# Graph attention: ScalarE makes the fp16 cast of the small-slope terms, VectorE subtracts it at the end of a head

## The chip, the cores and the metric

The kernel runs on one core of a Trainium2 chip. The metric is the device time of the whole program in microseconds (us). TensorE does the matmuls into PSUM, VectorE and ScalarE do the elementwise work, GpSimd the indirect transfers, and SyncE's queue starts the plain DMAs. In the rows they are PE, DVE, ACT, POOL and SP.

## What is computed

A graph attention layer (2048 tokens, 512 features, 16 heads of 32) is followed by an expert FFN with top-1 routing. The change is in the attention:

```
seq = (x @ W_seq).reshape(N, H, DH)                       # N = 2048, H = 16, DH = 32
scores = leaky_relu(score1[:, :, None] + score2[:, None, :], 0.2)
scores = scores + (1.0 - adj)[None] * MASK_VAL            # adj: 2048 x 2048, zeros and ones
attn = softmax(scores)
hidden = einsum('hij,jhd->ihd', attn, seq)
```

The exponential of a leaky ReLU has two branches, each a product of a factor of i and a factor of j. So the softmax-weighted sum is made of two matmuls with 0/1 matrices: over the edges where the score is positive (full slope), and over the other edges (slope 0.2). The values (32 and a column of ones, C = 33) are scaled by the factor of j. These scaled values are called terms here.

## The kernel before

**Stages.** The profile's first 97 us prepare x, the weights and the transposed adjacency. The 16 heads of the attention follow, from 97 to 554 us, then the output projection with the router, and from 662 us the 19 blocks of the experts.

**A head.** The 2048 source tokens are 16 tiles of 128 (j = 0 to 15), the 2048 target tokens 16 tiles as well, in four groups of four.

- ScalarE writes for each j a row tile `gm[j]` (128x2048) that says where the score is positive (L809). For 3 of the 16 j in even heads (4, 9, 13) and 4 in odd heads (4, 7, 10, 13) VectorE does it (L1076). Ahead of j = 5, and in heads 3, 7, 11 and 15 ahead of j = 11 too, ScalarE and then VectorE also split a chunk of expert weights (L796, L1053).
- VectorE masks two tiles at a time with the adjacency (L1088, or L1084 and L1086 for the pairs 4, 5 and 10, 11). These eight steps are called masks 0 to 7.
- TensorE starts a head with 192 matmuls of the small-slope terms with the plain adjacency (L1478). Then come, for each j, 16 pairs of matmuls (L1465 with the full-slope terms, L1466 with the small-slope terms) that wait for the mask of j. The last four j are done group by group, so that a group's sums end early.
- After masks 0 and 1 of head h VectorE reads the sums of head h - 1 out of PSUM, group by group (L1038, L1039), and combines them after masks 2 and 3.

**The terms.** In head h VectorE makes the terms of head h + 1 in six steps (`make_bd`), two of them behind each of masks 4, 5 and 6: the small-slope product `bw2` in fp32 (L1015), its fp16 cast (L1018), the rest of it as a second fp16 term (L1021), and the full-slope product, which is split into three bf16 terms (L1023, L1026, L1029). The semaphore `bd_chain` counts the steps. TensorE waits for three of them at a head's start and for all six behind the 192 matmuls:

```
pe.wait_ge(bd_chain, BD_STEPS * h + 3)
...
pe.wait_ge(bd_chain, BD_STEPS * (h + 1))
```

**What sets the order.** Each engine works through its own list in order, and semaphores tie the lists. There is one `gm` for all heads: a row of head h + 1 can be written when TensorE is through with that row of head h (`g_used`). So ScalarE runs ahead of VectorE by up to a head, and VectorE ahead of TensorE by a few masks.

Of the kernel before, what the change touches and what calls it, by code (L numbers as in the profile page):

```python
# [20 lines left out]
def gat_moe_kernel(nc, x, adj, w_seq, a1, a2, w_out, b_out, router_w, w1, b1, w2, b2, out):  # L21
# [4 lines left out]
    ALU = mybir.AluOpType  # L26
    ACT = mybir.ActivationFunctionType
# [4 lines left out]
    P = 128  # L32
    N, D = x.shape
    DH = a1.shape[0]
    H = D // DH
    NT = N // P
    KC = D // P
    C = DH + 1
# [22 lines left out]
    TG = 2  # L61
    TPG = NT // TG
    PAIRS = H // 2
    BD_STEPS = 6
    GROUPS = 4
    GT = NT // GROUPS
    TAIL_J = 4
# [42 lines left out]
    with ctx:  # L110
# [3 lines left out]
        def sb(name, shape, dt, offset=None):  # L114
            size = {fp32: 4, i32: 4, fp16: 2, bf16: 2, u8: 1, i8: 1}[dt]
            for n in shape[1:]:
                size *= n
            if offset is None:
                offset = at[0]
                at[0] += (size + 31) // 32 * 32  # L120
            return nc.alloc_sbuf_tensor_at(name, shape, dt, offset=offset)
# [32 lines left out]
        fac_b = sb("fac_b", [P, NT, H], fp32)  # L154
# [11 lines left out]
        bda = [sb(f"bda{b}", [P, NT, QB, C], fp32) for b in range(2)]  # L166
        bda_top = [t[:, :, :, :].bitcast(bf16).rearrange("p t q (c k) -> p t q c k", k=2)[:, :, :, :, 1] for t in bda]
        bdt = [sb(f"bdt{b}", [P, NT, QD, C], fp16) for b in range(2)]
        bw2 = sb("bw2", [P, NT, C], fp32)
# [165 lines left out]
        def sem(name):  # L335
            return ctx.enter_context(nc.semaphore(name))
# [19 lines left out]
        factors, top_mm, factors_act = sem("factors"), sem("top_mm"), sem("factors_act")  # L356
        s1_stored, turned_mm, turned_read = sem("s1_stored"), sem("turned_mm"), sem("turned_read")
        s1_loaded = [sem(f"s1_loaded{b}") for b in range(2)]
        bd_chain = sem("bd_chain")
        ones_col = sem("ones_col")  # L360
        pre_loaded = [sem(f"pre_loaded{b}") for b in range(2)]
        pre_hi, pre_lo = sem("pre_hi"), sem("pre_lo")
# [366 lines left out]
        def _(act):  # L729
# [63 lines left out]
            def split_hi(g):  # L793
                act.wait_ge(pre_loaded[g % 2], 16 * (g // 2 + 1))
                at_least(act, pre_stored[g % 2], 32 * (g // 2))
                act.activation(pre_hl[g % 2][:, 0, :], stage[g % 2][:, :], ACT.Copy, scale=SCALE).then_inc(pre_hi, 1)  # L796

            for h in range(H):
                act.wait_ge(s1_loaded[h % 2], 16 * (h // 2 + TG))
                for j in range(NT):  # L800
                    if j in PRE_AT and PRE_AT.index(j) < len(PRE_OF[h]):
                        split_hi(PRE_OF[h][PRE_AT.index(j)])
                    if h == H - 1 and j == NT // 2:
                        act.wait_ge(wo_loaded, 16)
                        act.activation(wo_hi[:, :, :], wo_f[:, :, :], ACT.Copy, scale=SCALE).then_inc(whi_done, 1)
                    if j in ON_DVE[h % 2]:
                        continue
                    at_least(act, g_used, NT * (h - 1) + j + 1)
                    act.activation(gm[j], s1row[h % 2][:, :], ACT.Relu, bias=steep_bias[:, j, h:h + 1], scale=STEEP).then_inc(step_ready, 1)  # L809

            def chunk_hi(c):

# [87 lines left out]
        def _(dve):  # L900
# [109 lines left out]
            def make_bd(h, b, k):  # L1010

                done = BD_STEPS * h
                v = vext[:, :, h, :]
                if k == 0:
                    dve.tensor_tensor(bw2[:, :, :], v, fac_d[:, :, h:h + 1].to_broadcast([P, NT, C]), ALU.mult).then_inc(bd_chain, 1)  # L1015
                elif k == 1:
                    dve.wait_ge(bd_chain, done + 1)
                    dve.tensor_copy(bdt[b][:, :, 0, :], bw2[:, :, :]).then_inc(bd_chain, 1)  # L1018
                elif k == 2:
                    dve.wait_ge(bd_chain, done + 2)  # L1020
                    dve.tensor_tensor(bdt[b][:, :, 1, :], bw2[:, :, :], bdt[b][:, :, 0, :], ALU.subtract).then_inc(bd_chain, 1)  # L1021
                elif k == 3:
                    dve.tensor_tensor(bda[b][:, :, 0, :], v, fac_b[:, :, h:h + 1].to_broadcast([P, NT, C]), ALU.mult).then_inc(bd_chain, 1)  # L1023
                elif k == 4:
                    dve.wait_ge(bd_chain, done + 4)
                    dve.tensor_tensor(bda[b][:, :, 1, :], bda[b][:, :, 0, :], bda_top[b][:, :, 0, :], ALU.subtract).then_inc(bd_chain, 1)  # L1026
                else:
                    dve.wait_ge(bd_chain, done + 5)
                    dve.tensor_tensor(bda_top[b][:, :, 2, :], bda[b][:, :, 1, :], bda_top[b][:, :, 1, :], ALU.subtract).then_inc(bd_chain, 1)  # L1029

            def read_group(h, g):

# [32 lines left out]
            def head(h, first, last):  # L1065
                hh = h % 2
                dve.wait_ge(s1_loaded[hh], 16 * (h // 2 + TG))
                made_dve, made_act = STEPS_DVE[h], STEPS_ACT[h]
                for jp in range(NT // 2):
                    for j in (2 * jp, 2 * jp + 1):  # L1070
                        if j in PRE_AT and PRE_AT.index(j) < len(PRE_OF[h]):
                            split_lo(PRE_OF[h][PRE_AT.index(j)])
                        if j in ON_DVE[hh]:
                            if not first:
                                dve.wait_ge(g_used, NT * (h - 1) + j + 1)
                            dve.tensor_scalar(gm[j], s1row[hh][:, :], neg_s2[:, j, h:h + 1], SEVEN_BITS, ALU.is_gt, ALU.mult).then_inc(on_dve, 1)  # L1076
                            made_dve += 1
                        else:
                            made_act += 1
                    at_least(dve, on_dve, made_dve)  # L1080
                    dve.wait_ge(step_ready, made_act)
                    pair, edges = two_rows(gm_all, 2 * jp), two_rows(adj8, 2 * jp)
                    if 2 * jp in OTHERS:
                        dve.tensor_tensor(pair, pair, edges, ALU.bitwise_and).then_inc(pair_masked, 1)  # L1084
                        dve.wait_ge(pair_masked, len(OTHERS) // 2 * h + OTHERS.index(2 * jp) // 2 + 1)
                        dve.tensor_tensor(two_rows(others_all, OTHERS.index(2 * jp)), pair, edges, ALU.bitwise_xor).then_inc(g_ready, 2)  # L1086
                    else:
                        dve.tensor_tensor(pair, pair, edges, ALU.bitwise_and).then_inc(g_ready, 2)  # L1088
                    if not first and jp == 1:
                        for g in range(GROUPS):  # L1090
                            read_group(h - 1, g)
                    if not first and jp in (2, 3):
                        combine(h - 1, jp - 2)
                    if not last and 4 <= jp < 4 + BD_STEPS // 2:
                        k = 2 * (jp - 4)
                        if k == 0 and not first:
                            dve.wait_ge(g_used, NT * h)
                        make_bd(h + 1, 1 - hh, k)
                        make_bd(h + 1, 1 - hh, k + 1)

            for k in range(3):
                make_bd(0, 0, k)
            dve.wait_ge(factors_act, 3)
            for k in range(3, BD_STEPS):
                make_bd(0, 0, k)
            chain(dve, factors, dve.tensor_scalar(fac_r[:, :, :], fac_r[:, :, :], -1.0 / DSCALE, None, ALU.mult), 10)
            for h in range(H):
# [284 lines left out]
        def _(pe):  # L1392
# [76 lines left out]
            def head(h, b, first):  # L1469
                src_a = bda_top[b].rearrange("p t q c -> p t (q c)")  # L1470
                src_t = bdt[b][:, :, :, :].rearrange("p t q c -> p t (q c)")
                pe.wait_ge(bd_chain, BD_STEPS * h + 3)
                for g in range(GROUPS):
                    if not first:
                        pe.wait_ge(group_read, GROUPS * (h - 1) + g + 1)
                    for it in range(g * GT, (g + 1) * GT):
                        for j in BY_SUM:
                            pe.matmul(sums[:, it, WB:WB + WD], adj8[:, j, it * P:(it + 1) * P].bitcast(fp8), src_t[:, j, :],  # L1478
                                      start=(j == 0 and it % 2 == 0), stop=False, skip_group_check=True)
                pe.wait_ge(bd_chain, BD_STEPS * (h + 1))  # L1480
                for j in range(NT - TAIL_J):
                    pe.wait_ge(g_ready, NT * h + j + 1)
                    for g in range(GROUPS):
                        ins = masked(j, g, src_a, src_t)
                    ins.then_inc(g_used, 1)
                for g in range(GROUPS):
                    for j in range(NT - TAIL_J, NT):
                        if g == 0:
                            pe.wait_ge(g_ready, NT * h + j + 1)
                        ins = masked(j, g, src_a, src_t)  # L1490
                        if g == GROUPS - 1:
                            ins.then_inc(g_used, 1)
                    if g < GROUPS - 1:
                        ins.then_inc(group_done, 1)
# [133 lines left out]
```

## Time and profile before

| what | value |
|---|---|
| time, median of 3 runs | 1085.86 us (1083.16 to 1089.44) |
| the profiled execution: time | 1084.46 us |
| the profiled execution: span from first to last instruction | 1082.7 us |
| granted TensorE clock, mean over the span | 0.972 |
| TensorE matmul busy | 989.7 us (91%) |
| VectorE busy | 753.1 us (70%) |
| ScalarE busy | 686.1 us (63%) |
| GpSimd busy | 78.7 us (7%) |
| share of the chain that ended last | PE 53%, DVE 3% |

The shares are means over stages with different limits. VectorE and ScalarE are busy at nine tenths and more in the first half of the span and at a quarter in the second, where the experts keep TensorE alone busy. The times below are counted from the span's start. A row of windows has the window's ends and length, then for PE, PEld (weight loads), DVE, ACT and POOL the busy time with the number of instructions in brackets, then the granted TensorE clock, the DMA share and GB/s. A row of waits says who waited for whom, the total, the times and the longest.

### The profile page before, as it was taken

Reading aid. Unit: us, or ns where it says so; the run is one execution under the profiler, and the core shown is the slowest. Engines: PE = TensorE matmul, PEld = TensorE weight load, DVE = VectorE, ACT = ScalarE, POOL = GpSimd, SP = SyncE. Lnnn points to the kernel's source line nnn. Section 1 sums busy time; section 2 is a strip of 40 time slices with the busy share of each in tenths; the row PEclk is TensorE's granted clock in tenths of the full one; section 3 lists DMA queues with packets and bytes.
Section 4 is the critical chain, followed back from the end, with each engine's and each line's share of the span. In section 5 each row is a group of like instructions: output and inputs, shape, how many; then the busy total and the mean of one; then the engine's idle time right before and its main releaser. Section 6 shows DMA issues by size and latency. Waiting matters only on the chain.

```text
span 1082.7 us, 38341 instructions
## 1 busy us (share of the span) xinstructions
PE 989.7 (91%) x17326; PEld 824.7 (76%) x17326; DVE 753.1 (70%) x1154; ACT 686.1 (63%) x767; POOL 78.7 (7%) x96
## 2 busy tenths in 40 slices
PE   4997789999998999899979966999999999999996
PEld 2566689999998999898966655677767776777674
DVE  6996799999999999999999976443323332333232
ACT  5896999999998999889738762333322332233221
POOL 6220000000000000000000002121000100110000
PEclk9999999999999999999989966999999999999998
DMA  8784323533353334543146768761000103663700
GB/s 302 248 308 106 137 85 131 179 122 120 119 178 139 119 120 145 172 159 120 42 167 242 270 194 320 285 236 41 21 21 21 41 22 111 241 264 123 315 11 21
DMA packets 49399, 162.88 MB, mean 150 GB/s; under 512 B 14994, under 2 KB 15250, under 8 KB 41300
## 3 DMA queue, kind: packets, MB, share of 16 engines
q1 hardware_dynamic: 43876, 141.80, 36.3%
q0 software_dynamic: 5360, 18.63, 4.8%
q8 instruction: 136, 2.23, 0.9%
q14 instruction: 27, 0.22, 0.1%
HBM read 117.54 MB, written 42.88 MB: 148 GB/s over the span
## 4 chain that ended last, share of the span: by engine, by line
PE 53%; DVE 3%; issue 2%; DMA 1%; ACT 0%; POOL 0%; DVEq 0%; POOLq 0%; ACTq 0%
PE psum L1586 18%; PE psum L1598 17%; PE psum L1465 5%; PE psum L1530 4%; PE psum L1466 3%; PE psum L1478 2%; PE psum L1538 1%; PE psum L1566 1%; PE psum L1511 1%; PE psum L1519 1%; DMA out_dram<-y_sb,to_now 0%; DMA xg<-x_dram,from_now 0%; PE psum L1528 0%; DVE lo_hot L1263 0%; DVE gm L1088 0%
## 5 line engine op out<-in xcount | busy, mean ns | idle before, releaser
L809 ACT ACTIVATE gm<-s1row,steep_bias 128x2048 int8<-128x2048 f32 x200 | 382.0, 1988 | 19.4 <-PE psum L1466 17.5
L1465 PE MATMUL psum<-bda,gm 128*128 128x99 bf16 x4096 | 322.8, 209 | 23.1 <-DVE gm L1088 14.4
L1465 PEld LDWEIGHTS psum<-bda,gm 128*128 128x128 fp8e4 x4096 | 317.5, 97 | 27.0 <-DVE gm L1088 16.1
L1466 PE MATMUL psum<-bdt,gm 128*128 128x66 f16 x3072 | 244.5, 194 | 5.4 <-issue 5.3
L1466 PEld LDWEIGHTS psum<-bdt,gm 128*128 128x128 fp8e4 x3072 | 238.3, 98 | 0.4 <-issue 0.4
L1586 PEld LDWEIGHTS psum<-xgT,wall 128*128 128x128 f16 x3648 | 207.6, 98 | 5.7 <-issue 1.4
L1586 PE MATMUL psum<-xgT,wall 128*128 128x128 f16 x3648 | 209.2, 221 | 1.2 <-DVE wall L1128 1.2
L886 ACT ACTIVATE hid<-psum,b_all 128x128 f32<-128x128 f32 x304 | 86.9, 368 | 192.7 <-PE psum L1586 192.6
L1598 PE MATMUL psum<-wall,hidT 128*128 128x512 f16 x912 | 202.9, 379 | 0.0
L1598 PEld LDWEIGHTS psum<-wall,hidT 128*128 128x128 f16 x912 | 87.5, 98 | 99.1
L1088 DVE TENSOR_TENSOR gm<-gm,adj 128x1024 int32<-128x1024 int32 x96 | 114.7, 1221 | 10.4 <-ACT gm L809 7.5
L1327 DVE SCALAR_TENSOR_TENSOR y_sb<-psum,b_all 128x512 f32<-128x512 f32 x19 | 13.1, 692 | 152.1 <-PE psum L1598 152.1
L1478 PE MATMUL psum<-bdt,adj 128*128 128x66 f16 x3072 | 102.2, 195 | 10.5 <-DVE bdt L1021 5.4
L1478 PEld LDWEIGHTS psum<-bdt,adj 128*128 128x128 fp8e4 x3072 | 100.0, 98 | 11.6 <-issue 11.6
L1377 DVE TENSOR_SCALAR hidT<-hid 128x512 f16<-128x512 f32 x76 | 32.6, 429 | 107.4 <-ACT hid L886 107.4
L1466 PE MATMUL psum<-bdt,others 128*128 128x66 f16 x1024 | 84.1, 195 | 0.0
L1466 PEld LDWEIGHTS psum<-bdt,others 128*128 128x128 fp8e4 x1024 | 80.6, 98 | 4.4 <-issue 4.4
L867 ACT ACTIVATE xgT<-psum 128x1024 f16<-128x1024 f16 x19 | 19.4, 1023 | 88.9 <-PE psum L1566 88.9
L1076 DVE TENSOR_SCALAR gm<-s1row,neg_s 128x2048 int8<-128x2048 f32 x56 | 71.7, 1281 | 0.0
L1379 DVE SCALAR_TENSOR_TENSOR hidT<-hid,hidT 128x512 f16<-128x512 f32 x76 | 52.6, 692 | 2.6
L1053 DVE SCALAR_TENSOR_TENSOR pre_hl<-stage,pre_hl 128x2048 f16<-128x2048 f32 x20 | 45.8, 2288 | 2.6 <-ACT pre_hl L796 2.6
L721 POOL DMA_INDIRECT out_dram<-y_sb,to_now x19 | 18.8, 989 | 337.9 <-DVE to_now L1285 314.6
(228 smaller groups left out, 1113.6 us busy)
## 6 DMA issues: line engine op xcount, KB each, us to landing
wall<-wsp SPq DMA_DIRECT2D x16, 2048.0 KB, 12.1
stage<-in_L_ffn_w_dram SPq DMA_DIRECT2D x28, 1024.0 KB, 7.6
wsp<-pre_hl SPq DMA_DIRECT2D x40, 512.0 KB, 3.5
adj_in<-in_adj_dram SPq DMA_DIRECT2D x16, 1024.0 KB, 5.0
s1row<-s_dram SPq DMA_DIRECT2D x14, 1024.0 KB, 4.9
wsp<-wall SPq DMA_DIRECT2D x16, 512.0 KB, 7.5
x_in<-in_x_dram SPq DMA_DIRECT2D x16, 256.0 KB, 5.4
px<-in_x_dram SPq DMA_DIRECT2D x16, 256.0 KB, 3.0
```

The lines of the kernel that those rows point to most:

```text
L809: act.activation(gm[j], s1row[h % 2][:, :], ACT.Relu, bias=steep_bias[:, j, h:h + 1], scale=STEEP).then_inc(step_ready, 1)
L886: act.activation(hid[g % 2][:, q, :], bank[g][:, q * P:(q + 1) * P], ACT.Gelu_apprx_tanh, bias=b1_now[:, f:f + 1], scale=UNSCALE).then_inc ...
L1053: dve.scalar_tensor_tensor(pre_hl[g % 2][:, 1, :], stage[g % 2][:, :], SCALE, pre_hl[g % 2][:, 0, :], ALU.mult, ALU.subtract).then_inc(pre ...
L1076: dve.tensor_scalar(gm[j], s1row[hh][:, :], neg_s2[:, j, h:h + 1], SEVEN_BITS, ALU.is_gt, ALU.mult).then_inc(on_dve, 1)
L1088: dve.tensor_tensor(pair, pair, edges, ALU.bitwise_and).then_inc(g_ready, 2)
L1379: dve.scalar_tensor_tensor(hidT[:, 1, g * FQ:(g + 1) * FQ, :], hid[g % 2][:, :, :], HSCALE, hidT[:, 0, g * FQ:(g + 1) * FQ, :], ALU.mult, ...
L1465: pe.matmul(sums[:, it, 0:WB], gm[j][:, it * P:(it + 1) * P].bitcast(fp8), src_a[:, j, :], start=False, stop=(j == NT - 1), skip_group_che ...
L1466: ins = pe.matmul(sums[:, it, WB:WB + WD], small[:, it * P:(it + 1) * P].bitcast(fp8), src_t[:, j, :], start=False, stop=(j == NT - 1), sk ...
L1478: pe.matmul(sums[:, it, WB:WB + WD], adj8[:, j, it * P:(it + 1) * P].bitcast(fp8), src_t[:, j, :], start=(j == 0 and it % 2 == 0), stop=Fa ...
L1530: ins = pe.matmul(out_bank(t), hT[b][:, s, c, :], (wo_hi, wo_lo)[w][:, c, :], start=False, stop=(n == len(terms) - 1))
L1586: ins = pe.matmul(bank[g][:, q * P:(q + 1) * P], w[:, c, f * P:(f + 1) * P], xgT[t % 2][:, s, c, :], start=(i == 0), stop=(i == len(up) - 1))
L1598: ins = pe.matmul(bank[4 + t % 2], hidT[:, s, f, :], w[:, f, :], start=(f == 0 and i == 0), stop=(f == FC - 1 and i == 2))
```

## The change

The cast of the small-slope product goes from VectorE to ScalarE, which does it behind its last row of a head (`terms_high`). VectorE's steps are five now and come in another order: one each behind masks 4, 5 and 6, and two behind mask 7. The subtraction that needs ScalarE's cast is the last of them. TensorE waits for all five steps at the start of a head, and for none behind the 192 matmuls.

```diff
-    BD_STEPS = 6
+    BD_STEPS = 5
...
+            def terms_high(h):
+                act.wait_ge(bd_chain, BD_STEPS * h + 1)
+                act.activation(bdt[h % 2][:, :, 0, :], bw2[:, :, :], ACT.Copy).then_inc(bd_cast, 1)
+
+            terms_high(0)
             for h in range(H):
...
+                if h + 1 < H:
+                    terms_high(h + 1)
...
                 if k == 0:
                     dve.tensor_tensor(bw2[:, :, :], v, fac_d[:, :, h:h + 1].to_broadcast([P, NT, C]), ALU.mult).then_inc(bd_chain, 1)
                 elif k == 1:
-                    dve.wait_ge(bd_chain, done + 1)
-                    dve.tensor_copy(bdt[b][:, :, 0, :], bw2[:, :, :]).then_inc(bd_chain, 1)
+                    dve.tensor_tensor(bda[b][:, :, 0, :], v, fac_b[:, :, h:h + 1].to_broadcast([P, NT, C]), ALU.mult).then_inc(bd_chain, 1)
                 elif k == 2:
                     dve.wait_ge(bd_chain, done + 2)
+                    dve.tensor_tensor(bda[b][:, :, 1, :], bda[b][:, :, 0, :], bda_top[b][:, :, 0, :], ALU.subtract).then_inc(bd_chain, 1)
+                elif k == 3:
+                    dve.wait_ge(bd_chain, done + 3)
+                    dve.tensor_tensor(bda_top[b][:, :, 2, :], bda[b][:, :, 1, :], bda_top[b][:, :, 1, :], ALU.subtract).then_inc(bd_chain, 1)
+                else:
+                    dve.wait_ge(bd_cast, h + 1)
                     dve.tensor_tensor(bdt[b][:, :, 1, :], bw2[:, :, :], bdt[b][:, :, 0, :], ALU.subtract).then_inc(bd_chain, 1)
...
-                    if not last and 4 <= jp < 4 + BD_STEPS // 2:
-                        k = 2 * (jp - 4)
+                    if not last and jp >= 4:
+                        k = jp - 4
                         if k == 0 and not first:
                             dve.wait_ge(g_used, NT * h)
                         make_bd(h + 1, 1 - hh, k)
-                        make_bd(h + 1, 1 - hh, k + 1)
+                        if jp == NT // 2 - 1:
+                            make_bd(h + 1, 1 - hh, k + 1)
...
-                pe.wait_ge(bd_chain, BD_STEPS * h + 3)
+                pe.wait_ge(bd_chain, BD_STEPS * (h + 1))
...
-                pe.wait_ge(bd_chain, BD_STEPS * (h + 1))
```

VectorE's list before, from mask 4 of head 10 on: the steps of the terms stand between the masks (`gm<-gm,adj`), two by two, and the last two rows are masks 0 and 1 of head 11.

```order
L1015 TENSOR_TENSOR bw_85<-vext,fac_d 128x528 [waits g_used]
L1018 CAST bdt_84<-bw_85 128x16x33 [waits bd_chain]
L1084 TENSOR_TENSOR gm<-gm,adj_79 128x1024 [waits step_ready,on_dve]
L1086 TENSOR_TENSOR others<-gm,adj_79 128x1024 [waits pair_masked]
L1021 TENSOR_TENSOR bdt_84<-bw_85,bdt_84 128x16x33 [waits bd_chain]
L1023 TENSOR_TENSOR bda_82<-vext,fac_b 128x16x33
L1076 TENSOR_SCALAR gm<-s1row_88,neg_s_76 128x2048 [waits g_used]
L1088 TENSOR_TENSOR gm<-gm,adj_79 128x1024 [waits step_ready,on_dve]
L1026 TENSOR_TENSOR bda_82<-bda_82 128x16x33 [waits bd_chain]
L1029 TENSOR_TENSOR bda_82<-bda_82 128x16x33 [waits bd_chain]
L1088 TENSOR_TENSOR gm<-gm,adj_79 128x1024 [waits step_ready,on_dve]
L1088 TENSOR_TENSOR gm<-gm,adj_79 128x1024 [waits on_dve,step_ready,s1_loaded1]
```

The same place of VectorE's list in the changed kernel (its line numbers are some lines higher: L1022 is the small-slope product, L1033 its subtraction, L1092 and L1088 the masks).

```order
L1022 TENSOR_TENSOR bw_85<-vext,fac_d 128x528 [waits g_used]
L1088 TENSOR_TENSOR gm<-gm,adj_79 128x1024 [waits step_ready,on_dve]
L1090 TENSOR_TENSOR others<-gm,adj_79 128x1024 [waits pair_masked]
L1024 TENSOR_TENSOR bda_82<-vext,fac_b 128x16x33
L1080 TENSOR_SCALAR gm<-s1row_88,neg_s_76 128x2048 [waits g_used]
L1092 TENSOR_TENSOR gm<-gm,adj_79 128x1024 [waits step_ready,on_dve]
L1027 TENSOR_TENSOR bda_82<-bda_82 128x16x33 [waits bd_chain]
L1092 TENSOR_TENSOR gm<-gm,adj_79 128x1024 [waits step_ready,on_dve]
L1030 TENSOR_TENSOR bda_82<-bda_82 128x16x33 [waits bd_chain]
L1033 TENSOR_TENSOR bdt_84<-bw_85,bdt_84 128x16x33 [waits bd_cast]
L1092 TENSOR_TENSOR gm<-gm,adj_79 128x1024 [waits on_dve,step_ready,s1_loaded1]
```

Three steps stand ahead of the head's last mask instead of six, two stand behind it, ahead of the next head's masks, and the cast is gone.

ScalarE's list in the changed kernel, from the last rows of head 10 into head 11 (L814 writes a row tile, `bdt<-bw` is the cast, `pre_hl` the split of expert weights):

```order
L814 ACTIVATE gm<-s1row_88,steep_bias 128x2048 [waits g_used] x9
L800 ACTIVATE bdt_84<-bw_85 128x16x33 [waits bd_chain]
L814 ACTIVATE gm<-s1row_89,steep_bias 128x2048 [waits g_used,s1_loaded1]
L814 ACTIVATE gm<-s1row_89,steep_bias 128x2048 [waits g_used] x3
L796 ACTIVATE pre_hl_92<-stage_206 128x2048 [waits pre_stored1,pre_loaded1]
```

Before, the rows of head 11 stood right behind those of head 10. Now the cast stands between them and waits for VectorE's product of head 10.

## Rows read from the trace of the kernel before

**Rows 1.** Windows: the whole attention, heads 2-3, 4-7, 8-11 and 12-15

```profile
97.00:554.00 457.00, 421.51 (x11264) 417.18 (x11264) 431.98 (x494) 417.94 (x221) 0.52 (x1) 0.99 0.39 135
...
165.20:222.50 57.30, 52.33 (x1414) 51.73 (x1412) 55.19 (x64) 57.30 (x31) 0.00 (x0) 1.00 0.42 150
222.50:332.60 110.10, 104.23 (x2821) 103.28 (x2818) 107.55 (x124) 106.94 (x58) 0.00 (x0) 1.00 0.39 137
332.60:444.90 112.30, 105.57 (x2820) 104.50 (x2818) 108.49 (x124) 104.20 (x56) 0.00 (x0) 0.98 0.39 134
444.90:553.00 108.10, 103.96 (x2821) 103.28 (x2817) 103.59 (x119) 84.45 (x45) 0.00 (x0) 1.00 0.36 130
```

**Rows 2.** Waits, 140 to 554 us; columns total, times, longest

```profile
ACT gm L809 <- PE psum L1466: 17.5, 12, 3.1
...
PE psum L1465 <- DVE gm L1088: 11.6, 9, 1.8
...
DVE a_sb L1038 <- PE psum L1466: 6.1, 18, 0.9
PE psum L1466 <- issue: 5.3, 6, 1.6
...
PE psum L1465 <- issue: 4.2, 6, 1.5
...
PE psum L1478 <- issue: 3.1, 6, 0.9
```

**Rows 3.** Waits of TensorE for VectorE in heads 2-3, 4-7, 8-11

```profile
PE psum L1465 <- DVE gm L1088: 1.8, 1, 1.8
...
PE psum L1465 <- DVE gm L1088: 4.0, 3, 1.8
...
PE psum L1465 <- DVE gm L1088: 3.3, 3, 1.8
```

**Rows 4.** Waits in heads 12-15, 444.9 to 553 us

```profile
DVE a_sb L1038 <- PE psum L1466: 2.8, 7, 0.9
```

**Rows 5.** Timeline of VectorE, head 10; start, duration, line, operation, [idle before]

```profile
398.99 0.70 DVE L1015 TENSOR_TENSOR bw<-vext,fac_d 128x528 f32<-128x528 f32 x1
399.72 0.44 DVE L1018 CAST bdt<-bw 128x528 f16<-128x528 f32 x1
400.07 1.22 DVE L1084 TENSOR_TENSOR gm<-gm,adj 128x1024 int32<-128x1024 int32 x1
...
402.54 0.70 DVE L1021 TENSOR_TENSOR bdt<-bw,bdt 128x528 f16<-128x528 f32 x1
403.16 0.70 DVE L1023 TENSOR_TENSOR bda<-vext,fac_b 128x528 f32<-128x528 f32 x1
...
406.29 0.70 DVE L1026 TENSOR_TENSOR bda<-bda 128x528 f32<-128x528 f32 x1
407.03 0.81 DVE L1029 TENSOR_TENSOR bda<-bda 128x528 bf16<-128x528 f32 x1
407.73 3.48 DVE L1088 TENSOR_TENSOR gm<-gm,adj 128x1024 int32<-128x1024 int32 x3
```

**Rows 6.** Timeline of TensorE: its last two waits in head 7, head 8's first matmuls

```profile
325.72 0.22 PE L1465 MATMUL psum<-bda,gm 128*128 128x99 bf16 x1 [0.86 <-DVE gm L1088]
...
328.27 0.22 PE L1465 MATMUL psum<-bda,gm 128*128 128x99 bf16 x1 [1.77 <-DVE gm L1088]
...
332.59 0.60 PE L1478 MATMUL psum<-bdt,adj 128*128 128x66 f16 x14
```

**Rows 7.** Timeline of ScalarE: the last rows of head 10, the first of head 11

```profile
384.26 9.56 ACT L809 ACTIVATE gm<-s1row,steep_bias 128x2048 int8<-128x2048 f32 x5
395.18 7.68 ACT L809 ACTIVATE gm<-s1row,steep_bias 128x2048 int8<-128x2048 f32 x4 [1.35 <-PE psum L1466]
```

**Rows 8.** Groups of instructions by line: ScalarE's other casts to fp16

```profile
L796 ACT ACTIVATE pre_hl<-stage 128x2048 f16<-128x2048 f32 x20 | 37.9, 1895 | 3.2 <-DMA stage<-in_L_ffn_w_dram 3.2
...
L829 ACT ACTIVATE h_hl<-hn 128x512 f16<-128x512 f32 x16 | 10.0, 624 | 24.1 <-DVE hn L1146 24.1
```

More of the change, by code:

```diff
@@ L358, in gat_moe_kernel @@
         s1_loaded = [sem(f"s1_loaded{b}") for b in range(2)]
-        bd_chain = sem("bd_chain")
+        bd_chain, bd_cast = sem("bd_chain"), sem("bd_cast")
         ones_col = sem("ones_col")
@@ L1016, in make_bd @@
                 elif k == 1:
-                    dve.wait_ge(bd_chain, done + 1)
-                    dve.tensor_copy(bdt[b][:, :, 0, :], bw2[:, :, :]).then_inc(bd_chain, 1)
+                    dve.tensor_tensor(bda[b][:, :, 0, :], v, fac_b[:, :, h:h + 1].to_broadcast([P, NT, C]), ALU.mult).then_inc(bd_chain, 1)
                 elif k == 2:
                     dve.wait_ge(bd_chain, done + 2)
-                    dve.tensor_tensor(bdt[b][:, :, 1, :], bw2[:, :, :], bdt[b][:, :, 0, :], ALU.subtract).then_inc(bd_chain, 1)
[L1022 to L1029, printed above, removed]
+                    dve.tensor_tensor(bda[b][:, :, 1, :], bda[b][:, :, 0, :], bda_top[b][:, :, 0, :], ALU.subtract).then_inc(bd_chain, 1)
[4 more added lines that the diff above has]
+                    dve.wait_ge(bd_cast, h + 1)
+                    dve.tensor_tensor(bdt[b][:, :, 1, :], bw2[:, :, :], bdt[b][:, :, 0, :], ALU.subtract).then_inc(bd_chain, 1)
             def read_group(h, g):
@@ L1098, in head @@
                         make_bd(h + 1, 1 - hh, k)
-                        make_bd(h + 1, 1 - hh, k + 1)
-            for k in range(3):
-                make_bd(0, 0, k)
+                        if jp == NT // 2 - 1:
+                            make_bd(h + 1, 1 - hh, k + 1)
+            make_bd(0, 0, 0)
             dve.wait_ge(factors_act, 3)
-            for k in range(3, BD_STEPS):
+            for k in range(1, BD_STEPS):
                 make_bd(0, 0, k)
```

## The prediction

> **What bounds the kernel now.** The change touches only the attention, so I began with the windows of that stage. There three engines are full at once: of 457 us VectorE is busy 432, TensorE 421.5 and ScalarE 418 [rows 1]. Busy time does not tell which one sets the pace, so I read the waits next [rows 2]. ScalarE waits 17.5 us for TensorE to free a row tile; it runs ahead and sets no pace. TensorE waits 11.6 us for masks, VectorE 6.1 us for finished sums (in pieces of some 0.3 us), and VectorE hardly ever waits for ScalarE. So VectorE and TensorE share the pace. The reader is to see one more thing in these rows: TensorE also pauses 5.3 + 4.2 + 3.1 = 12.6 us in which no releaser is seen ("issue"). I count these pauses as TensorE's own work, since they come without anybody being late.
>
> Last I asked in which heads TensorE waits for VectorE. Of the 11.6 us, 1.8 + 4.0 + 3.3 = 9.1 lie in heads 2 to 11 [rows 3], the other 2.5 in head 1. In heads 12 to 15 the answer has no such row; VectorE waits 2.8 us for TensorE there [rows 4]. The last quarter of the attention is TensorE's own.
>
> **The change, part by part.**
>
> *VectorE, what goes away.* The spacing of starts in head 10 gives the price of each step as it stands in the list [rows 5]. Product to cast 0.73, cast to the next mask 0.35, subtraction 0.62, full-slope product 0.62, its first rest to its second 0.74, the second to the mask 0.70: 3.76 us. A step that follows one on which it depends costs 0.74, one that doesn't 0.62. Afterwards there are four of 0.62 and the bf16 one of 0.70: 3.18 us. VectorE saves 0.58 us in each of the 15 heads that make terms, 8.7 us in all.
>
> *VectorE, what moves.* The head's last mask starts 407.73 - 398.99 = 8.74 us behind the first product [rows 5]. Ahead of it 3 x 0.62 = 1.86 us of steps are left instead of 3.76, so it comes 1.90 us earlier. Two steps (1.32 us) now stand between it and the next head's masks 0 and 1, and with that ahead of the reading of the sums. When TensorE isn't late it ends a head 332.59 - 328.27 = 4.3 us after it got the last mask [rows 6]. VectorE comes to the last of its four reads some 4.9 us behind that mask (two masks of 1.16 and three reads, which I put at 0.9 each from the timeline), and 6.2 us behind it after the change. So VectorE no longer stumbles over the 0.32 us waits at the reads, and it can get 1.3 us further ahead of TensorE than now.
>
> *ScalarE.* The trace has no cast of 528 elements on ScalarE. Its casts of 512 and 2048 elements take 0.624 and 1.895 us [rows 8], that is 0.83 ns an element, so 528 take 0.64; one following another starts some 0.09 us before the end, so the slot is 0.55 us. The lower bound is 0.35 (VectorE's slot for the same cast [rows 5]), the upper one 1.9, the longest fp16 cast there is. I take 0.55, since 512 and 528 are all but the same.
> What is queued behind the wait are the row tiles of the next head. ScalarE ends the rows of head 10 at 393.8 and starts head 11 at 395.2 [rows 7], but VectorE's product is there only at 399.7 [rows 5]. So the cast stalls ScalarE, and head 11 starts at 399.75 + 0.55 = 400.3, 5.1 us later than now. This shift comes once, not once a head: ScalarE is then held to VectorE's pace, and its 17.5 us of waiting for TensorE turn into waiting for the product. The first who can suffer is mask 1 of the next head. It needs rows 0 to 3, ready at 400.3 + 7.7 = 408.0; VectorE comes to it at 407.73 + 2 x 1.16 = 410.05 now, and 0.58 earlier after the change. A slack of 1.5 us is left. In later masks VectorE has reads and combines of its own to do, and the slack is larger. In the whole ScalarE has 106.9 us of work in heads 4 to 7 where VectorE has 107.5 [rows 1]; less some overlap with its waits it is about 104, and four casts make it 106.3.
>
> *The first head.* Heads 0 and 1 hang on ScalarE. The cast at the start and the one behind head 0 cost 0.35 + 0.55 = 0.9 us there, so of the 1.90 us by which mask 7 of head 1 moves up 1.0 is left. The terms of head 0 are whole some 1.5 us later than its third step is now, but TensorE waits for head 0's masks anyway.
>
> *TensorE.* Its wait for all five steps at the start of a head costs nothing: the last step ends 1.3 us behind the last mask, TensorE needs at least 4.3 us from there to the head's end. If ScalarE's cast came more than 3 us late this cover would be gone, and all 192 matmuls would wait with it.
>
> *What a rule of the notes makes of it.* For cheap elementwise work the Trainium skill ("ScalarE: Activation LUTs", Rules for kernel authors) says to use VectorE rather than ScalarE, since VectorE is up to about three times faster per element. The rows agree in direction (0.35 against 0.55 us a slot). If one engine's time were worth as much as the other's, the move would lose 15 x 0.2 = 3 us by that rule; by the waits it is VectorE's time that TensorE waits for.
>
> **The sum.** TensorE can gain no more than what it waits for VectorE: 9.1 us in heads 2 to 11 and 1.0 in head 1. VectorE's offer is 8.7 us, and up to 6.1 us more of waits at the reads. So TensorE is the tighter limit, at 10.1 us. Not all of it is had. In head 7, which has a second split of weights, TensorE waits 0.86 + 1.77 = 2.63 us [rows 6], and head 11 is built the same. Against each stand 0.58 us saved and 1.3 us of further lead; 0.75 stays, 1.5 in both. ScalarE's narrow slack and the last head I put at 0.3. That gives 10.1 - 1.8 = 8.3 us. The profiled execution took 1084.5 us; it becomes 1076.2. The median of the runs shown is 1.4 us above that execution, so I forecast 1077.6 us, 0.8% faster.
>
> **The rivals.** Half a per cent, 5.4 us, is about what a measurement of this kernel tells from no change.
>
> *The pauses are not TensorE's own.* If the 12.6 us of pauses shrink as the waits do, VectorE is the limit: 8.7 us and some 4 us of its waits, 12.5 us, time 1073.4. For it speaks that no releaser is named, against it that they also come in heads 12 to 15, where TensorE waits for nobody. The Trainium skill ("Runtime: NRT & Kernel Launch", Instruction fetch mechanics) says that a long program is streamed in and that this is mostly hidden; by that rule the pauses would not be a fixed cost of TensorE's program. Chance 0.13.
>
> *TensorE takes it back.* The gain of the light heads is lost since TensorE is the slower one in them, and new pauses or a lower granted clock fill part of the heavy ones. Only the savings of heads 3, 7 and 11 by VectorE's own 0.58 and half of the rest come through: 2 to 5 us, time 1082. For it speaks how little all three engines differ. Chance 0.25.
>
> *ScalarE becomes the bound.* At the upper price of 1.9 us, four heads take ScalarE 104 + 7.6 = 111.7 us, against 110.1 now. Some four such groups lose 6 us: time 1092. It decides from a slot of 1.5 us on, where ScalarE reaches today's pace; the same slack guards mask 1. Against it stand both rows of ScalarE's casts. Chance 0.08, with a small loss of another kind 0.10 in all.
>
> *The change does nothing.* It would if VectorE's time were hidden. Heads 3, 7 and 11 show that it isn't; this is within the second rival.
>
> **How the numbers follow.** Forecast 0.52, its own range 1074.5 to 1080.4; larger gain 0.13; small or no gain 0.25; slower 0.10. Faster by over 0.5% (under 1080.4) holds the forecast, the first rival and little of the second: 0.65. Same: 0.25, slower 0.10. The range reaches down to 1071.5, under the larger gain, and up to 1086, over the second rival, and leaves out the bound on ScalarE.
>
> **What the profile would show.** If right: VectorE's cast is gone, ScalarE has 16 casts of about 0.64 us, 15 of them behind a row 15 and most with an idle time of 1 to 5 us ahead that VectorE's product ends. ScalarE's waits for TensorE fall from 17.5 us to near none. The waits of TensorE for masks fall from 11.6 to some 2 us, those of VectorE at the reads from 6.1 to under 3. The pauses stay near 12 us. The attention ends 8 us earlier. VectorE's wait for ScalarE at masks 0 and 1 beyond head 1 stays under 1 us; if it comes in most heads, my slack of 1.5 us is wrong and the gain goes. If TensorE waits at the first of its 192 matmuls, the new wait for all steps isn't covered. If the pauses change by more than 3 us, the time does too, and I would be wrong by as much.

## The result, and the profile after

The changed kernel takes 1070.08 us (median of 4 runs, 1070.01 to 1071.18), the kernel before 1086.14 beside it (1083.16 to 1089.44). The ratio is 0.9861, with a 95% interval of 0.984 to 0.9882: 1.4% or 16.1 us faster, nearly twice the 8.3 us that were forecast, and outside the range. The span went from 1082.7 to 1068.3 us. The last matmul of the attention starts at 537.7 us instead of 552.9, so all of the gain, 15.3 us, lies in the attention. From there to the program's last matmul it takes 521.0 us instead of 520.1. By the starts of the heads the gain is 1.0 us in heads 0 and 1, 2.7 in heads 2 and 3, 3.5 in heads 4 to 7, 5.4 in heads 8 to 11 and 2.6 in heads 12 to 15, where the forecast had next to nothing.

The waits of the changed kernel come first, in the stretch from 140 us to the end of the attention; they answer to [rows 2]. The columns are total, times, longest.

```profile
PE psum L1469 <- DVE gm L1092: 3.5, 5, 1.0
...
PE psum L1469 <- issue: 2.1, 3, 1.4
PE psum L1470 <- issue: 2.0, 3, 1.5
ACT bdt L800 <- DVE bw L1022: 1.9, 5, 0.5
...
PE psum L1469 <- DVE others L1090: 1.0, 2, 0.6
...
DVE a_sb L1042 <- PE psum L1470: 0.7, 2, 0.5
...
PE psum L1482 <- issue: 0.2, 1, 0.2
```

TensorE's waits for masks fell from 11.6 to 3.5 + 1.0 = 4.5 us, 7.1 less. VectorE's waits at the reads fell from 6.1 to 0.7. ScalarE no longer waits for TensorE (17.5 us before), it waits 1.9 us for VectorE's product. So far this is the forecast. The surprise is in the rows with "issue": TensorE's pauses fell from 12.6 to 2.1 + 2.0 + 0.2 = 4.3 us. These 8.3 us and the 7.1 of the masks make 15.4, the whole gain.

The timeline of VectorE in head 10 (start, duration, line, operation), which answers to [rows 5]:

```profile
390.73 0.70 DVE L1022 TENSOR_TENSOR bw<-vext,fac_d 128x528 f32<-128x528 f32 x1
391.35 1.22 DVE L1088 TENSOR_TENSOR gm<-gm,adj 128x1024 int32<-128x1024 int32 x1
...
396.95 0.70 DVE L1027 TENSOR_TENSOR bda<-bda 128x528 f32<-128x528 f32 x1
397.57 1.22 DVE L1092 TENSOR_TENSOR gm<-gm,adj 128x1024 int32<-128x1024 int32 x1
398.70 0.81 DVE L1030 TENSOR_TENSOR bda<-bda 128x528 bf16<-128x528 f32 x1
399.39 0.69 DVE L1033 TENSOR_TENSOR bdt<-bw,bdt 128x528 f16<-128x528 f32 x1
400.00 2.36 DVE L1092 TENSOR_TENSOR gm<-gm,adj 128x1024 int32<-128x1024 int32 x2
```

The last mask starts 397.57 - 390.73 = 6.84 us behind the first product, where it was 8.74. Two steps stand behind it, and VectorE doesn't stop before the last of them: ScalarE's cast is long done there.

The timeline of ScalarE at the same place answers to [rows 7]:

```profile
378.32 13.35 ACT L814 ACTIVATE gm<-s1row,steep_bias 128x2048 int8<-128x2048 f32 x7
391.57 0.65 ACT L800 ACTIVATE bdt<-bw 128x528 f16<-128x528 f32 x1
392.12 7.66 ACT L814 ACTIVATE gm<-s1row,steep_bias 128x2048 int8<-128x2048 f32 x4
```

The cast takes 0.65 us and its slot is 392.12 - 391.57 = 0.55. The four rows that mask 1 of head 11 needs end at 399.78, and VectorE starts that mask near 401.2, so ScalarE's slack there is some 1.4 us.

### The profile page after: what moved, and what is told of

Same layout as the page of the kernel before. It is cut to its first block, busy times and chain, and to the rows that moved or that the text cites. A ratio compares the mean times of both kernels' runs of the same rounds, so it can differ in the third digit from the quotient of the medians.

```text
span 1068.3 us, 38325 instructions
## 1 busy us (share of the span) xinstructions
PE 988.9 (93%) x17326; PEld 824.4 (77%) x17326; DVE 744.4 (70%) x1138; ACT 694.1 (65%) x783; POOL 79.1 (7%) x96
## 3 DMA queue, kind: packets, MB, share of 16 engines
q8 instruction: 136, 2.23, 0.8%
## 4 chain that ended last, share of the span: by engine, by line
PE 54%; DVE 3%; issue 2%; DMA 1%; ACT 0%; POOL 0%; DVEq 0%; POOLq 0%; ACTq 0%
PE psum L1589 18%; PE psum L1601 17%; PE psum L1469 5%; PE psum L1533 4%; PE psum L1470 3%; PE psum L1482 2%; PE psum L1541 1%; PE psum L1569 1%; PE psum L1514 1%; PE psum L1522 1%; DMA xg<-x_dram,from_now 0%; PE psum L1531 0%; DMA out_dram<-y_sb,to_now 0%; DVE lo_hot L1267 0%; DVE wall L1132 0%
## 5 line engine op out<-in xcount | busy, mean ns | idle before, releaser
L814 ACT ACTIVATE gm<-s1row,steep_bias 128x2048 int8<-128x2048 f32 x200 | 382.0, 1987 | 0.0
L1469 PE MATMUL psum<-bda,gm 128*128 128x99 bf16 x4096 | 319.4, 208 | 12.2 <-DVE gm L1092 5.0
L1092 DVE TENSOR_TENSOR gm<-gm,adj 128x1024 int32<-128x1024 int32 x96 | 116.0, 1221 | 12.0 <-ACT gm L814 9.0
L874 ACT ACTIVATE xgT<-psum 128x1024 f16<-128x1024 f16 x19 | 19.5, 1024 | 88.9 <-PE psum L1569 88.9
```

What stands on the lines that cost most here:

```text
L1469: pe.matmul(sums[:, it, 0:WB], gm[j][:, it * P:(it + 1) * P].bitcast(fp8), src_a[:, j, :], start=False, stop=(j == NT - 1), skip_group_che ...
```

## The experiments

Thirteen runs were made; e10 is the changed kernel again. Three theories stood at the start. A: VectorE sets the pace, and TensorE's pauses give way. B, the forecast's: TensorE's work with its pauses is the limit. C: only the removed cast counts. Beside the runs the table has sums over the traces, from 140 us to the attention's end: TensorE's pauses at multiples of 256 of its instructions (gaps between starts of matmuls less 0.05), and the start of the attention's last matmul. These two columns come from one execution each; the changed kernel, which has two (changed and e10), shows 6.1 and 6.7 us of pauses. This way of counting finds 15.5 us of pauses before, where the view of waits shows 12.6, since that view counts from the modelled end of a matmul.

```
kernel                     median us  ratio to before (95%)      pauses us  last matmul us
before                     1086.1     1                          15.5       552.9
changed                    1070.1     0.9861 (0.9840-0.9882)      6.1       537.7
e1 order alone             1075.3     0.9889 (0.9851-0.9928)      4.9       542.3
e2 cast alone              1077.9     0.9921 (0.9902-0.9941)     11.4       545.4
e3 cast on both            1074.8     0.9885 (0.9846-0.9924)      4.6       543.0
e4 ScalarE casts twice     1074.1     0.9880 (0.9841-0.9919)      4.9       542.2
e5 before, small loads     1083.1     0.9950 (0.9924-0.9975)      3.9       549.4
e6 changed, small loads    1069.1     0.9826 (0.9781-0.9872)      2.5       537.6
e7 changed, more traffic   1091.1     1.0035 (1.0010-1.0060)     25.7       557.2
e8 gaps filled             1069.9     0.9833 (0.9810-0.9856)     10.0       538.5
e9 gaps filled, one row    1069.3     0.9835 (0.9810-0.9860)      7.9       538.0
e10 changed again          1069.5     0.9834 (0.9812-0.9856)      6.7       537.4
e11 before, loads later    1082.0     0.9954 (0.9940-0.9967)      8.3       548.3
e12 as e9, loads later     1067.6     0.9820 (0.9804-0.9836)      4.3       535.7
e13 changed, loads later   1070.5     0.9842 (0.9828-0.9855)      5.0       538.1
```

Each ratio is to the kernel before as it ran beside that kernel. The kernel before had medians of 1086.1 to 1088.2 in the five sets of runs, which is why ratios and medians don't order the kernels quite alike.

### Is it the order or the cast?

**e1** keeps the cast on VectorE and only takes the new order; TensorE waits for the full count of steps at a head's start, as in the change. The lines show where the steps stand, against the kernel before; the steps are also numbered anew, and k = 2 is VectorE's cast.

```diff
-                        k = 2 * (jp - 4)
-                        make_bd(h + 1, 1 - hh, k)
-                        make_bd(h + 1, 1 - hh, k + 1)
+                        for k in ((0,), (1, 2), (3,), (4, 5))[jp - 4]:
+                            make_bd(h + 1, 1 - hh, k)
```

> Theory A (VectorE sets the pace of a head, TensorE's pauses give way with the timing of transfers): the cast stays on VectorE, so VectorE's own work per head falls only by the two gaps between dependent steps, some 0.1 to 0.2 us, 2 to 3 us in all. But its last mask comes earlier against the reads of the sums, so most of its 6.1 us of waits at the reads goes. Gain 6 to 8 us, time near 1079. Theory B (TensorE's own work with its pauses is the limit, the gain beyond 10 us has another source): the order alone takes away the waits of TensorE for masks, gain 8 to 10 us as well. Theory C (the gain comes from taking the cast off VectorE alone): under 2 us.

**e2** takes the cast to ScalarE but leaves all of VectorE's steps ahead of the last mask. The lines are against the changed kernel, as are those of e3, e4 and e6 to e9.

```diff
-                        make_bd(h + 1, 1 - hh, k)
-                        if jp == NT // 2 - 1:
-                            make_bd(h + 1, 1 - hh, k + 1)
+                        for k in ((0, 1), (2, 3), (4,), ())[jp - 4]:
+                            make_bd(h + 1, 1 - hh, k)
```

> The cast goes to ScalarE, but all of VectorE's steps stay ahead of the head's last mask. Theory A: VectorE saves its 0.6 us a head, 8 to 9 us, and keeps the short waits for TensorE at the reads; gain 8 to 10 us, time near 1077. Theory B: no more than TensorE's waits for masks that 0.6 us a head can remove, 4 to 6 us. Theory C: all of the change's 16 us.

By the ratios the order alone gives 12 us (8 to 16), the cast alone 9 (6 to 11), and both together 15 to 18. By the start of the attention's last matmul it is 10.6, 7.5 and 15.3 us: for the order somewhat more than any theory had (6 to 10), and for both less than the sum. VectorE's own work explains only part of e1. Where VectorE meets no wait, the last masks of an even head and the one before it are 26.15 us apart in the kernel before, 25.90 in e1 and 25.68 in e2. That is 0.25 and 0.47 us a head, 3.8 and 7.0 us over 15 heads. So e2 gains about what VectorE saves, and e1 some 7 us more than that. The waits of e1:

```profile
PE psum L1463 <- DVE gm L1088: 7.1, 9, 1.0
...
PE psum L1463 <- DVE others L1086: 1.9, 3, 1.1
PE psum L1464 <- issue: 1.8, 3, 1.0
...
DVE a_sb L1038 <- PE psum L1464: 0.5, 1, 0.5
```

And those of e2:

```profile
PE psum L1467 <- DVE gm L1092: 7.5, 10, 1.3
DVE a_sb L1042 <- PE psum L1468: 5.1, 16, 0.5
PE psum L1467 <- issue: 3.7, 4, 1.5
PE psum L1468 <- issue: 3.2, 5, 1.0
PE psum L1480 <- issue: 1.9, 6, 0.4
```

With the new order VectorE's waits at the reads are gone (0.5 us, 6.1 before), which is most of those 7 us, and the pauses are small. With the cast alone both stay: 5.1 us at the reads, 8.8 us of pauses. Theory C falls. The pauses go with the order, and no theory had said why.

### What sets the pace after the change?

**e3** lets VectorE make a cast of the product too, which nobody reads.

```diff
                 elif k == 1:
+                    dve.wait_ge(bd_chain, done + 1)
+                    dve.tensor_copy(bdt[b][:, :, 1, :], bw2[:, :, :])
```

> The changed kernel, in which VectorE makes a cast of bw2 as well, into a place that is written over later, so only VectorE's work grows, by 0.35 to 0.45 us in each of the 15 heads. Theory A: every bit of it is seen, 5 to 7 us over the changed kernel's 1070, time 1075 to 1077. Theory B (TensorE is the limit in the changed kernel): 0 to 2 us, time 1070 to 1072.

**e4** makes ScalarE's cast twice.

```diff
+                act.activation(bdt[h % 2][:, :, 1, :], bw2[:, :, :], ACT.Copy).then_inc(bd_cast, 1)
                 act.activation(bdt[h % 2][:, :, 0, :], bw2[:, :, :], ACT.Copy).then_inc(bd_cast, 1)
...
-                    dve.wait_ge(bd_cast, h + 1)
+                    dve.wait_ge(bd_cast, 2 * (h + 1))
```

> The changed kernel, in which ScalarE makes its cast twice (the first into the second term's place, which VectorE writes over), 0.55 us more a head. Theory A with the slack of 1.3 us that the trace after the change shows at mask 1: 0 to 2 us over 1070, since VectorE still sets the pace. If ScalarE has become the limit: 8 us over, time 1078.

e3 costs 4.7 us by the medians and 5.3 by the attention's last matmul, all of the 5.2 us that VectorE has more to do (15 x 0.35). The intervals of the ratios of e3 and of the changed kernel overlap, so the traces decide: in ten of the 14 heads from 2 on the last mask stands 0.33 to 0.36 us further behind that of the head before (25.90 for 25.55 us in the even ones). VectorE sets the pace of the changed kernel, and theory B is wrong for it. e4 costs 4 us by the medians and 4.5 by the last matmul, of 8.3 (15 x 0.55), more than the 0 to 2 that A allowed. Its waits show where: VectorE waits for ScalarE's rows seven times, each time at mask 1 of an odd head (3 to 15). In the even heads the spacing stays at 25.55. So the slack of 1.4 us is used up over two heads, not in each.

```profile
PE psum L1470 <- DVE gm L1093: 5.1, 7, 1.0
DVE gm L1093 <- ACT gm L815: 3.4, 7, 0.9
```

### What are the pauses?

If TensorE's instructions are counted in the trace, all pauses lie at number 193 or 194 of a block of 256, the same place in each block. The page has a DMA queue for instructions:

```profile
q8 instruction: 136, 2.23, 0.9%
```

136 packets of 16.4 KB (2.23 MB): TensorE's 34,833 instructions are 136 such blocks and 17 over, so that is one packet for each block. The Trainium skill ("Runtime: NRT & Kernel Launch", Instruction fetch mechanics) says that a sequencer refills its instruction memory in blocks of 256 through a DMA queue of its own, and that this is mostly hidden. The trace agrees with the first half. On the second it shows when it isn't so. In head 10 of the kernel before, TensorE stops in the middle of a row of masks that had long been there (timeline of TensorE):

```profile
398.23 0.21 PE L1465 MATMUL psum<-bda,gm 128*128 128x99 bf16 x1
399.16 0.19 PE L1466 MATMUL psum<-bdt,gm 128*128 128x66 f16 x1 [0.72 <-issue]
```

The packet for the block that begins there started at 396.85 us, only 1.4 us ahead of 398.23, and the DMA engines were nearly full (0.85 and 0.89): the windows of that stretch end with clock, DMA share, GB/s.

```profile
392.00:396.80 4.80, 4.80 (x140) 4.80 (x137) 4.69 (x6) 3.45 (x2) 0.00 (x0) 1.00 0.85 270
396.80:399.20 2.40, 1.68 (x45) 1.56 (x43) 2.31 (x3) 2.40 (x3) 0.00 (x0) 1.00 0.89 328
```

Over all 15 traces, 1230 block boundaries lie in these stretches. Four of them, all in e7, have a packet that started only after the end of the old block; they paused 3.4 us on average. The other 1226, sorted by the lead, the time from the packet's start to the end of the old block:

```
lead us        boundaries   with a pause   mean pause us
0    to 1.0        16           16             1.60
1.0  to 1.5        30           30             1.01
1.5  to 2.0        88           88             0.46
2.0  to 2.25       44           34             0.21
2.25 to 2.5        41            5             0.03
over 2.5         1007            5             0.00
```

What ties a pause to its packet best is the other end: in the 182 pauses over 0.1 us the next matmul started 2.35 us behind the packet's start (median; 2.2 to 2.6 us in nine of ten), whatever the lead.

Where the DMA engines were under half busy in the 3 us ahead of the packet, it started 0.5 us behind the last boundary and led by 4.1 (kernel before); where they were busier, 2.4 us behind it, with a lead of 2.5. **e5** and **e6** test it by taking away traffic: of 18 of the 20 loads of expert weights only a 128x128 piece is left, so three experts work without their full weights. The stores of the split weights stay.

```diff
+                if g < 2:
...
+                else:
+                    sp.dma_start(stage[g % 2][:, 0:P], w1[0, 0:P, 0:P]).then_inc(pre_loaded[g % 2], 16)
```

> The kernel before, in which the loads of expert weights during the attention (1 MB each, 18 of 20) bring only a 128x128 piece, so the weights of three experts are wrong; the splits and stores stay. Theory A (TensorE's pauses are late fetches of its instructions, delayed by these transfers): pauses at multiples of 256 instructions fall from 12.6 to under 5 us, what is left belongs to the loads of score rows; VectorE's waits at the reads fall with them; time 3 to 6 us under 1086. Theory B (the pauses belong to TensorE's program): pauses stay at 12 us and the time within 1 us.

> The changed kernel with the same small loads (the weights of three experts are wrong). Theory A: pauses fall from 4.3 us to 1 or 2, but VectorE sets the pace and hardly waits for TensorE, so the time stays within 1 us of 1070. Theory B: the time falls by what the pauses fall, or not at all if they stay.

**e7** adds traffic to the changed kernel, a copy of 1 MB behind each of the 18 loads.

```diff
+            def extra(g):
+                sp.dma_start(spare[:, :], w1[g % E, 0:P, :]).then_inc(extra_done, 16)
...
                         load_pre(g + 2)
+                        if g > 0:
+                            sp.wait_ge(extra_done, 16 * g)
+                        extra(g)
...
```

> The changed kernel, in which each of the 18 loads of expert weights in the attention is followed by a copy of 1 MB from HBM to HBM that nothing reads. Theory A (pauses at block boundaries are instruction fetches behind such transfers): pauses rise from some 6 to 12 us and more; TensorE has waits for masks of 4 to 5 us to pay with, so the time rises by clearly less, 2 to 6 us over 1070. Theory B (pauses belong to the program): pauses and time unchanged within 1 us.

The pauses do what the traffic says: 15.5 to 3.9 us in e5, 6.1 to 2.5 in e6, 6.1 to 25.7 in e7. The last one cost 21 us by the medians, and 19.5 at the attention's last matmul. I had expected the waits for masks to pay for much of it. They could pay only 3.6 us: from 140 us to the attention's end they fell from 4.5 to 0.9. A lower clock took some 5 us back (an estimate, half of 3 x 3.4 us). The granted clock from 140 us to the attention's end was 0.98, where the changed kernel had 1.00, and behind three of the four longest pauses (4.4, 3.5 and 2.9 us) it stood at the lower level, 1.2 GHz, for 3.4 us each. VectorE now waits for TensorE. The waits of e7, from 97 to 540 us:

```profile
DVE a_sb L1051 <- PE psum L1479: 16.4, 30, 3.0
PE psum L1478 <- issue: 11.2, 8, 4.2
PE psum L1479 <- issue: 10.1, 8, 3.3
```

In e5 it is the other way round. 11.6 us of pauses go, and only 3.5 us reach the end of the attention. Its waits for masks are up from 11.6 to 14.4 + 1.2 = 15.6 us. Here too the clock was a little lower, 0.99 for 1.00: at the lower level for two stretches of 3.4 us where the kernel before had one.

```profile
PE psum L1468 <- DVE gm L1091: 14.4, 12, 1.8
DVE a_sb L1041 <- PE psum L1469: 2.9, 7, 1.0
...
PE psum L1468 <- DVE others L1089: 1.2, 3, 0.4
```

So pauses cost in full only where TensorE is the late one. Nobody waited for a score row in e7, so the wait of SyncE's queue for the copies isn't what cost the time.

### Why are there fewer pauses with the new order?

The traces pointed to the moment at which the weights are loaded. SyncE's queue starts such a load behind VectorE's split, and VectorE comes to the split from the reads of the sums. In the kernel before it waits there for TensorE, so the load stands at a fixed place of TensorE's program: 5.4 to 5.7 us into the head in 10 of 13 heads. In e2 it is so in 9 of 13; in the changed kernel in one, the others have 5.8 to 7.6 us, and e1 is like it (two of 13). Rows of SyncE and TensorE in head 10, before:

```profile
387.15 0.41 PE L1478 MATMUL psum<-bdt,adj 128*128 128x66 f16 x8
...
392.60 0.79 SPq L518 DMA_DIRECT2D stage<-in_L_ffn_w_dram  x1
```

In the changed kernel, whose packet for the same block started at 383.99, ahead of the load, and led by 4.6 us (the head's first matmul is at 377.76, just ahead of the row shown):

```profile
377.82 2.35 PE L1482 MATMUL psum<-bdt,adj 128*128 128x66 f16 x69
...
385.34 0.45 SPq L518 DMA_DIRECT2D stage<-in_L_ffn_w_dram  x1
```

**e11**, **e12** and **e13** move nothing but this moment, in the kernel before, in e9 and in the changed kernel.

```diff
                     store_pre(g)
                     if g + 2 < PRE:
+                        sp.wait_ge(g_ready, NT * h + (6, 12)[g - PRE_OF[h][0]])
                         load_pre(g + 2)
```

> The kernel before, in which SyncE's queue starts each load of expert weights only when the mask behind the split is made, some 1.7 us later; nothing else changes. Phase theory: loads start some 7 us into a head, the fetches of the block crossed at 6.5 to 8.4 us are ahead of them, and pauses fall from 15.5 us to 10 or less. As in the run with small loads a third to a half of that reaches the time: 2 to 4 us under the kernel before. If the order of VectorE's steps is what matters: pauses and time unchanged within 1 us.

> The changed kernel with the loads moved the same way. Phase theory: pauses 6 us to 3 or 4, but VectorE sets the pace in most heads, so at most 1 us under 1070. Else unchanged.

In e11 the load of head 10 starts 393.28 - 386.23 = 7.05 us into the head instead of 5.45, and the pause of that block is gone (lead 2.7). TensorE crosses the boundary ahead of that block 6.0 to 6.3 us into the head in all three kernels. Before, the load starts 0.8 us ahead of the boundary and the packet 3.4 us behind it; in e11 the load starts 0.8 us behind the boundary and the packet 2.1; in the changed kernel it is 1.6 and 0.2.

```profile
386.23 1.46 PE L1479 MATMUL psum<-bdt,adj 128*128 128x66 f16 x41
...
393.28 0.39 SPq L518 DMA_DIRECT2D stage<-in_L_ffn_w_dram  x1
```

Its pauses fall from 15.5 to 8.3 us and the time by 5 us, with an interval of the ratio that stays below 1 (0.994 to 0.9967). With VectorE's order untouched, the moment of the loads alone takes 7.2 us of pauses, where the whole change takes 9.4. In e13 the pauses go from 6.1 to 5.0 and the time doesn't move: there VectorE sets the pace.

### Is there more to have?

**e8** fills gaps: independent steps stand between a compare and the mask that needs it, and between mask and xor. The lines show the second of these.

```diff
                     if 2 * jp in OTHERS:
                         dve.tensor_tensor(pair, pair, edges, ALU.bitwise_and).then_inc(pair_masked, 1)
+                        if not first and jp == 2:
+                            combine(h - 1, 0)
+                        if not last and jp == 5:
+                            make_bd(h + 1, 1 - hh, 1 + hh)
...
```

> The changed kernel, in which independent steps of the terms and combines stand between VectorE's dependent pairs (compare then mask, mask then xor), so that some 0.7 us of gaps a head go, without any work removed. Theory A: VectorE sets the pace, but ScalarE is only 0.15 us a head behind it; gain 2 to 4 us over the changed kernel, time 1066 to 1068. If TensorE were the limit: none.

**e9** also gives VectorE one row more in every fourth head.

```diff
-    ON_DVE = ((4, 9, 13), (4, 7, 10, 13))
+    ON_DVE = ((4, 9, 13), (4, 7, 10, 13), (4, 7, 9, 13), (4, 7, 10, 13))
...
```

> As the last, and VectorE also takes row 7 in heads 2, 6, 10 and 14 (1.3 us more on VectorE, 1.9 less on ScalarE in each). Theory A: with VectorE at about 105 us and ScalarE at 104.5 for four heads and TensorE's work with small pauses at 105, gain 5 to 7 us over the changed kernel, time 1063 to 1066. If ScalarE's slack isn't the limit in the last one, no better than it.

> The changed kernel itself, beside these: 1070 us, 0.986 of before.

**e12** is e9 with the wait of e11.

> The variant with filled gaps and one more row on VectorE, loads moved the same way. Its VectorE waits 5.7 us for TensorE, so TensorE is the limit. Phase theory: pauses fall from 8 to 4 or 5 us and nearly all of it reaches the time, 1066 to 1067.5. Else 1069.

e8 and e9 miss: 1069.9 and 1069.3, where the changed kernel ran at 1069.5 beside them. In e8 VectorE's waits at the reads rose from 0.7 to 9.0 us, about what the gaps were to give:

```profile
DVE a_sb L1042 <- PE psum L1476: 9.0, 23, 1.3
PE psum L1475 <- issue: 5.2, 8, 1.8
...
PE psum L1476 <- issue: 1.9, 3, 0.8
```

VectorE was faster, so it waited for TensorE, the loads were back at 5.4 or 5.5 us in 5 of 13 heads, and the pauses rose from 6.7 (e10) to 10.0. e12 puts the loads right again: 4.3 us of pauses and 1067.6 us, the fastest of all. e13, which ran beside it, is at 1070.5; the intervals of the two ratios overlap a little, so the 3 us are likely and not shown.

## Why the prediction was wrong

**What sets the pace.** I said that VectorE and TensorE share it. In the kernel before VectorE was already the nearer limit: e5 takes 11.6 us of pauses from TensorE and gets 3.5 at the attention's end, e2 takes 7.0 us of work from VectorE and gets 7.5. I also said that the last quarter is TensorE's own. Heads 12 to 15 gained 2.6 us all the same, since what TensorE lost there were pauses (4.9 us before, 2.4 now, at block boundaries).

**VectorE's saving, 0.58 us a head.** Right. Heads 4, 6, 8 and 10, in which VectorE met no wait, had their last mask 26.15 us behind that of the head before, in the timelines, and have it 25.55 us behind now, 0.60 less. The last mask is 6.84 us behind the first product, as 8.74 - 1.90 had it.

**Two steps moved behind the last mask.** The sign and the cause were right, the size of waits at the reads too (6.1 to 0.7). I used it only to pay for TensorE's waits in the heads with two splits. e1 shows that it is the larger half of the change: 10.6 us at the attention's end, of which 3.8 are the two gaps that the new order also closes.

**ScalarE.** Right: slot 0.55 us, a shift that comes once, no wait of VectorE at mask 1 beyond head 1. I had forecast idle times of 1 to 5 us ahead of most casts. There are 1.9 us in all, since ScalarE, once shifted, comes to the cast just as the product does. The factor of three that the prediction takes from the Trainium skill ("ScalarE: Activation LUTs", Rules for kernel authors) is stated there for bf16 and operations of one source; this cast reads fp32, and its slots of 0.55 and 0.35 us give 1.6. The 3 us that the move would lose by that rule were not lost: e2, the move by itself, gains 7.5.

**TensorE's waits.** They went from 11.6 to 4.5 us, where I had 10.1 - 1.8 = 8.3 less; 7.1 was measured. The wait for all five steps at a head's start stayed covered.

**The step that failed.** "I count these pauses as TensorE's own work, since they come without anybody being late." On it rested the next, "So TensorE is the tighter limit, at 10.1 us", which left VectorE's offer of 8.7 + 6.1 = 14.8 us partly unused. What came at the attention's end is 15.3. The pauses fell by 8.3 us in the change (9.4 by the count at block boundaries), and e5, e6, e7 and e11 move them from outside without touching TensorE's program. They are fetches of its instructions that come late behind 1 MB transfers. The rival that held this had a chance of 0.13 and the time 1073.4; it was the right one, 3 us short. I argued against it that pauses also come in heads where TensorE waits for nobody. That is true and proves nothing: there VectorE waits for TensorE, and this is what ties the loads to the bad moment.

**What is left open.** e11 explains why the order leads to fewer pauses, but it stops at 8.3 us where e1 has 4.9. The loads of score rows, which e11 doesn't move, are issued at the last mask and so stand otherwise to TensorE's blocks too; that was not tried by itself. Five of the 182 pauses came with leads over 2.5 us, one of them 1.3 us long with a lead of 4.7 (e12); nothing here explains these.

## What to carry to other kernels

A pause with no releaser is not a fixed cost. Count the engine's instructions up to each one; if they fall on a fixed multiple, look at what the DMA engines carry there, and try to move a large transfer by a microsecond or two before touching the compute.

Where two engines meet once a round, the distance that one may run ahead is worth as much as the work that is taken off it. Moving two independent steps from ahead of the last producer to behind it gave 10.6 us here, 3.8 of them from two short gaps a head that closed with it.

When three engines are within some 3% of each other, a saving on one ends at the next. e8 freed some 0.6 us a head on VectorE (8.3 us of new waits over 15 heads) and gained nothing.

## What the runs showed that I had not expected

In these traces each block of 256 instructions of TensorE needs a packet that starts some 2.2 us ahead: with a lead of 0 to 2.0 us all 134 of 134 boundaries paused, over 2.5 us 5 of 1007. In quiet stretches the packet starts about 0.5 us behind the last boundary, so its lead is one block of work, 4 to 5 us here. Where the DMA engines were busier, with 1 MB transfers in flight, it started up to 4.2 us behind the boundary in the kernel before, and up to 6.7 in e7.

The kernel before spread over 1083 to 1095 us from run to run, the changed one over 1069.4 to 1071.2. Ten runs of e7, which has the most pauses, spread over 1085.8 to 1098.0 us, ten of e5 over 1080.1 to 1085.3. That would fit a kernel whose time hangs on where transfers meet fetches, but no run was made to show it.
